# A Mamba layer's weight casts on ScalarE and GpSimd, moved within and between steps

**Profiler page.** One profiled execution on the slowest core, in us unless ns is written; L12 is line 12 of the kernel. 1 busy time (PEld: TensorE's weight loads), 2 busy tenths in 40 slices (PEclk: granted clock), 3 DMA queues, 4 the chain that ended last, 5 costly groups with the idle time before them and its releaser, 6 DMA issues. The chain is left out here.

```text
span 1173.4 us, 19438 instructions
## 1 busy us (share of the span) xinstructions
PE 1028.0 (88%) x6973; PEld 857.6 (73%) x6973; DVE 794.1 (68%) x1772; ACT 690.0 (59%) x1267; POOL 336.3 (29%) x289
## 2 busy tenths in 40 slices
PE   4679999999999999999999958697287997899996
PEld 2367888878878788888788735586186885688885
DVE  5876767767676768676867685122567995667776
ACT  4267777676767776868677733133547775433332
POOL 5015245354454363534543330502400000000002
PEclk9899999999999999999999979898598998899998
DMA  7231002001020020010000054364210002400001
GB/s 252 91 89 47 8 4 69 4 23 49 6 66 6 4 68 4 24 48 6 22 5 7 1 143 97 103 174 140 62 47 1 1 2 82 126 1 1 1 1 37
DMA packets 55778, 56.47 MB, mean 48 GB/s; under 512 B 5364, under 2 KB 49112, under 8 KB 55683
## 3 DMA queue, kind: packets, MB, share of 16 engines
q1 hardware_dynamic: 54147, 51.17, 14.6%
q0 software_dynamic: 1536, 4.07, 1.1%
HBM read 46.92 MB, written 8.43 MB: 47 GB/s over the span
## 5 line engine op out<-in xcount | busy, mean ns | idle before, releaser
L209 PE MATMUL bank<-hT_hi,halves 128*128 128x256 f32 (+3 forms) x820 | 269.1, 328 | 23.3 <-DVEq L936 10.3
L931 DVE SCALAR_TENSOR_TENSOR arena<-bank,arena 128x255 f32<-128x255 f32 (+2 forms) x576 | 232.8, 475 | 73.4 <-ACT arena L795 73.4
L211 PE MATMUL bank<-hT_hi,halves 128*128 128x256 f32 (+3 forms) x820 | 252.7, 308 | 0.0
L210 PE MATMUL bank<-hT_lo,halves 128*128 128x256 f32 (+3 forms) x820 | 252.4, 308 | 0.0
L209 PEld LDWEIGHTS bank<-hT_hi,halves 128*128 128x128 f32 (+2 forms) x820 | 153.2, 187 | 47.8 <-issue 18.4
L815 ACT ACTIVATE bank<-bank 128x512 f32<-128x512 f32 x192 | 108.5, 583 | 106.7 <-PE bank L677 106.3
L210 PEld LDWEIGHTS bank<-hT_lo,halves 128*128 128x128 f32 (+2 forms) x820 | 153.6, 187 | 10.8 <-issue 1.8
L211 PEld LDWEIGHTS bank<-hT_hi,halves 128*128 128x128 f32 (+2 forms) x820 | 153.1, 187 | 11.1 <-issue 2.7
L945 DVE TENSOR_TENSOR arena<-bank,arena 128x512 f32<-128x512 f32 x192 | 126.5, 687 | 23.7 <-ACT bank L815 16.3
L795 ACT ACTIVATE arena<-bank,arena 128x256 f32<-128x256 f32 x192 | 98.1, 563 | 60.3 <-PE bank L211 60.3
L706 PE MATMUL bank<-arena 128*128 128x256 f32 x512 | 123.0, 384 | 6.4 <-POOL arena L889 6.4
(11 more groups left out here) (291 smaller groups left out, 1968.7 us busy)
## 6 DMA issues: line engine op xcount, KB each, us to landing
arena<-in_L_attn_Wx SPq DMA_DIRECT2D x8, 512.0 KB, 3.6
arena<-in_L_attn_Wz SPq DMA_DIRECT2D x8, 512.0 KB, 5.4
arena<-in_L_attn_Wout SPq DMA_DIRECT2D x8, 512.0 KB, 4.0
arena<-in_L_wmod SPq DMA_DIRECT2D x2, 1536.0 KB, 10.2
arena<-in_L_ffn_w_gate SPq DMA_DIRECT2D x8, 352.0 KB
arena<-in_L_ffn_w_up SPq DMA_DIRECT2D x8, 352.0 KB
arena<-in_L_ffn_w_down SPq DMA_DIRECT2D x8, 352.0 KB
x_slots<-y_acc SPq DMA_DIRECT2D x2, 1024.0 KB, 7.2
```

Of the source, the lines that this page charges most:

```text
L209: nc.tensor.matmul(out, left[0], right[0], start=first, stop=False)
L210: nc.tensor.matmul(out, left[0], right[1], start=False, stop=False)
L211: return nc.tensor.matmul(out, left[1], right[0], start=False, stop=last)
L931: nc.vector.scalar_tensor_tensor(out=acc[:, p_, m % 2, sh:], in0=pair_of(i, p_)[:, (m % 2) * S:(m % 2 + 1) * S - sh], scalar=conv_w[:, ct, ...
```

**Timings so far.**

| | before |
|---|---|
| time, median of 3 runs | 1176.37 us (1176.13 to 1180.43) |
| profiled execution: its own time, its span | 1175.22 us, 1173.4 us |
| mean granted TensorE clock | 0.945 |
| busy: TensorE, VectorE, ScalarE, GpSimd | 1028.0 us (88%), 794.1 (68%), 690.0 (59%), 336.3 (29%) |
| first and last cast of `split_hi` (28 casts) | start at 89.4 and 553.4 us |

**Task.**

```python
gate = h @ Wz; x_in = h @ Wx; B_in = h @ WB; C_in = h @ WC; dt_raw = h @ Wdt
xBC = silu(causal_conv4(concat(x_in, B_in, C_in)))      # 4 taps, plus conv_b
dt = softplus(dt_raw + dt_bias); dA = exp(-dt * exp(A_log))
state = dA_t * state + dt_t * x_t * B_t                 # scan over 256 tokens, per head
y_t = state . C_t + D * x_t
g = y * silu(gate)
out = (g * rsqrt(mean(g^2) + EPS) * norm_w) @ Wout
x = x + ga * out
```

**Change tried.** The four casts of the next group are no longer made in one piece at the end of step i % 4 == 0 but inside the following step, i % 4 == 1: x between the exponentials 1 and 2, B and C between exponential 3 and the third tap, z between the squares and exponential 5. The rests on GpSimd are made at the end of step i % 4 == 2 where it was i % 4 == 1.

```diff
--- before.py
+++ after.py
@@ -332,10 +332,10 @@
                 if n < 2:
                     eng.dma_start(c_cols[n * HG:(n + 1) * HG, r, 2].bitcast(F32), src[n][:, 0:P]).then_inc(ld_c[r], 16)
 
-        def split_hi(act, g):
+        def split_hi(act, g, some):
 
             act.wait_ge(ld_a, 16 * NW * (g + 1))
-            for raw, w in parts:
+            for raw, w in some:
                 nc.scalar.copy(w[:, g % 2, 0], raw).then_inc(act_whi, 1)
 
         def split_lo(pool, g):
@@ -835,6 +835,7 @@
                 gate(0, 1)
                 for i in range(STEPS):
                     more = i + 1 < STEPS
+                    next_group = i // B + 1 if i % B == 1 and i // B + 1 < GROUPS else 0
                     if more:
                         tap(i + 1, 0)
                     for c in range(2):
@@ -846,13 +847,19 @@
                         tap(i + 1, 1)
                     exps(i, 0)
                     exps(i, 1)
+                    if next_group:
+                        split_hi(act, next_group, parts[0:1])
                     exps(i, 2)
                     exps(i, 3)
+                    if next_group:
+                        split_hi(act, next_group, parts[1:3])
                     if more:
                         tap(i + 1, 2)
                     exps(i, 4)
                     if i:
                         squares(i - 1)
+                    if next_group:
+                        split_hi(act, next_group, parts[3:4])
                     exps(i, 5)
                     if not more:
                         roots(act, 0)
@@ -863,8 +870,6 @@
                         silu(i + 1, 2)
                         gate(i + 1, 1)
                         nc.scalar.activation(std[:, 0:1], ones[:, 0:1], ACT.Exp)
-                    if i % B == 0 and i // B + 1 < GROUPS:
-                        split_hi(act, i // B + 1)
                 squares(STEPS - 1)
 
             @block.gpsimd
@@ -912,7 +917,7 @@
                         nc.gpsimd.tensor_tensor(w_out[:, g % 2], w_out[:, g % 2],
                                                 bc(norm_w[:, XT * g:XT * (g + 1)].unsqueeze(2), [P, XT, D]),
                                                 ALU.mult).then_inc(pool_w, 1)
-                    if i % B == 1 and g + 1 < GROUPS:
+                    if i % B == 2 and g + 1 < GROUPS:
                         split_lo(pool, g + 1)
                 gated(STEPS - 1)
                 square_sum(STEPS - 1)
```

**Effect.** The kernel now needs 0.71% less time.

| | before | after |
|---|---|---|
| time, median of 6 runs each | 1176.25 us (1172.48 to 1180.43) | 1165.64 us (1163.21 to 1171.01) |
| ratio, 95% interval | | 0.9929 (0.9905 to 0.9953) |
| profiled execution: its own time, its span | 1175.22 us, 1173.4 us | 1170.99 us, 1169.2 us |
| mean granted TensorE clock of it | 0.945 | 0.933 |
| first to last of ScalarE's step marks (the one-element exponential) | 89.27 to 666.34: 577.07 us | 91.80 to 656.54: 564.74 us |

What follows compares the result with a forecast made beforehand. The prediction took TensorE as all but the limit where the change acts, busy 18.53 of 18.78 us per ordinary step. It summed (1.82 - 0.1 - 0.4) x 7 = 9.2 us saved, 1176.4 - 9.2 = 1167.2 us, between 1163 and 1172.

Steps and rivals of the forecast that it cites:

- The block costs 1.82 us in each of seven steps: Step beginning with ScalarE's casts: 20.60 us against an ordinary 18.78, 1.82 more; seven such steps, about 12.7 us.
- TensorE runs dry behind the copies: Same step: casts hold ScalarE 2.60 us when the tap and the transposes' copies are wanted; TensorE busy only 19.03 us.
- The casts go into gaps of ScalarE that are long enough for them: ScalarE: x cast, at most 1.05 us, fits 1.12 idle; B and C, under 0.8 together, fit 0.83.
- The z cast is charged 0.1 us: Before exponential 5: about 1 us into 0.57 idle, delays ScalarE some 0.4 us, nearly all absorbed; 0.1 us charged.
- TensorE waits about 0.4 us for the x rest: Next group's first projection: wants to start at 204.37 us, but GpSimd's x rest ends near 204.7; about 0.4 us wait.
- GpSimd's late gating costs what it costs today, one step earlier: GpSimd after the moved rests: late gating costs the same as before, one step earlier; no separate charge in the sum.
- the sum of 9.2 us: Total saving forecast over seven groups: (1.82 - 0.1 - 0.4) x 7 = 9.2 us.
- The strongest way to the other side: Projection's wait grows through tap, convolution, late gating to 1.8 us a group; time stays 1176 us; within 0.5%: chance 0.17.

**Why the prediction came out right, and which of its steps did not.**

The forecast was 1167 us, 9.2 us saved, and 1165.64 us came out, 10.6 us saved. The main cause is that a block of 2.6 us of casts on ScalarE no longer stands in front of two things that others wait for: the tap, ScalarE's share of the convolution that VectorE completes, and the copies of the transposed x, behind which TensorE makes the decays and ScalarE their exponentials. The step that held the block took 20.60 us where an ordinary one takes 18.78; now it and the step behind it take two ordinary ones, 37.55 us. With the casts spread and the rests left alone the kernel took 1162.16 us against 1174.93 us before; with the rests moved alone 1181.45 us; with the casts in one block in the same place one step later 1176.94 us.

- **The block costs 1.82 us in each of seven steps.** Right in size: the long step went from 20.60 us to the ordinary length, counted with the step behind it. The first of the seven groups of four steps saved 0.9 us more than the others, 2.56 us; its first step took 18.07 to 18.34 us in the four kernels without the block there and 19.97 to 20.97 us in the three that have it, so just behind the start-up the marks are no measure to a tenth.
- **TensorE runs dry behind the copies.** This step was right in part and named the smaller of two delays. In the long step TensorE idled 0.98 us behind the copies and was 1.20 us late by that. But it then waited for VectorE's masks and was 1.83 us late: the tap came 2.25 us late, VectorE's convolution behind it 2.24 us late, and the masks behind that had 0.45 us to spare, which leaves 1.79 of the 1.82 us. With the tap alone put in front of the block and the copies left behind it, TensorE waited longer for the copies, 1.25 us, and the step was shorter all the same, 20.23 us in place of 20.59. So the tap's delay ended last, yet curing it alone gave back only 0.36 us, because the delay of the copies and of the exponentials behind them, by then 1.45 to 1.47 us, came next.
- **The casts go into gaps of ScalarE that are long enough for them.** The x, B and C casts do fit, and ScalarE idled 0.15 and 0.22 us where it had idled 1.12 and 0.83. But the fit is not what pays. With all four casts in one block of 2.6 us between the second and the third of the step's six exponentials, where ScalarE had 1.12 us free, a group of four steps took 75.42 us against 75.45 us with the casts spread. The exponential came 1.3 us late, and its reader on VectorE was busy with its own convolution until then.
- **The z cast is charged 0.1 us.** It pushed ScalarE's next exponential back by 0.25 us where 0.4 was forecast, and cost nothing: the two steps concerned take 37.55 us together, and two ordinary ones 37.56.
- **TensorE waits about 0.4 us for the x rest.** Near in size: TensorE idled 0.25 us and was 0.31 us late by it, and the step grew to 19.14 us from an ordinary 18.78, by 0.36. It did so in six of the seven groups; in the first that step took 18.84 us.
- **GpSimd's late gating costs what it costs today, one step earlier.** Wrong twice. It comes one step later, and it no longer adds anything of note: before, the two steps behind the long one took 18.90 and 18.84 us, 0.18 us over two ordinary ones; now the gating's wait falls into the step that is late already, whose 0.36 us hold both. So the move of the rests costs 0.15 us a group by itself (75.45 against 75.30 us), where the forecast charged 0.4.

So a group saves 1.82 + 0.18 - 0.36 = 1.64 us where 1.32 was forecast, and the trace shows 1.66 (77.11 to 75.45). Over the seven groups, the first one's surplus included, the marks show 12.3 us. The medians differ by 10.6 us, while the ratio, 0.9929, stands for 8.4 us with an interval of 5.5 to 11.2; the stretches outside the steps differ by several microseconds from one execution to the next. The steps thus gained 3 us more than the sum of 9.2 us, and that the time still came out so near to 1167 us is in part luck.

The strongest way to the other side, the projection's wait passed on until it ate the gain, did not occur: the step behind that wait is ordinary again at 18.76 us.

The Trainium skill's page "Perfetto Trace Analysis", section "Optimizing Scalar/DVE Operations", advises that "If Scalar/Vector aren't saturated, but are causing bubbles on other engines, breaking up instructions may allow work to be completed sooner". The trace agrees with its condition: ScalarE is busy 59% of the span, and TensorE had a bubble of 0.98 us in the long step. But the block of 2.6 us left whole, in another place, did as well as the casts broken up (75.42 and 75.45 us for four steps), so here it was the place that counted.

**What to carry to other kernels.**

An engine that works through its instructions in order and is busy 59% of the time (13.70 of 18.78 us in an ordinary step here) can still cost 1.82 us for 2.60 us of housekeeping put at the wrong place: ask of each place not how long the engine idles there but when the reader of the next instruction could start at the earliest. The longest idle time on the bottleneck engine names one late input, not necessarily the one that sets the end; compare the starts of all engines with an ordinary step, mark to mark, and look for the delay that equals the loss. Look for the second largest as well: here it was 1.20 us against 1.82, and to cure the larger one alone gave back 0.36 us. When two moves are bundled in one change, look at each by itself: here one brought the gain and the other took 0.15 us a group back.

**What the runs showed of the hardware.**

The steps repeat to a few hundredths of a microsecond: the long step of the kernel before took 20.58 to 20.60 us in all seven groups. The time up to the first mark of the steps does not, though the kernels have the same instructions up to it: it was 89.27, 91.80, 93.16, 92.67, 90.06, 93.27 and 94.77 us in seven traces. For the first two of these the mean granted clock up to the mark was 0.92 and 0.85, between the two levels of 2.4 and 1.2 GHz (1.0 and 0.5 of full speed), with TensorE busy for 55.35 of 89.27 us and for 61.00 of 91.80. Beside such a spread, differences of 1 or 2 us between kernels are seen in the steps of a trace and hardly in a time.
